# A fused gating layer and FFN on eight cores: kept weights, seven raw buffers for W1, columns at multiples of 16, and six more turns by transfers

### Which function is being tuned?

```python
# x: (2, 8192, 1024); nine gates, eight of them with shifted values
x = x + _layernorm(_L0_attn_ref(_layernorm(x), gate_W, value_W, gamma, beta))
x = x + _layernorm(_L0_ffn_ref(_layernorm(x), W1, b1, W2, b2, scale))

def _L0_attn_ref(x, gate_W, value_W, gamma, beta):
    v = einsum('bld,ed->ble', x, value_W)
    stacked = stack([v] + [roll(v, -s, axis=1) for s in (-32, -16, -4, -1, 1, 4, 16, 32)], axis=2)
    gates = sigmoid(einsum('bld,ed->ble', x, gate_W)).reshape(B, L, 9, D)
    out = sum(stacked * gates, axis=2)
    return layernorm(out) * gamma + beta

def _L0_ffn_ref(x, W1, b1, W2, b2, scale):
    lt = x[:, 1:17, :]; even, odd = lt[:, ::2, :], lt[:, 1::2, :]
    m1, m2 = ...            # outer products of even and odd rows, shaped like W1 and W2
    h = einsum('bsd,hd->bsh', x, W1) + scale * einsum('bsd,bhd->bsh', x, m1) + b1   # H = 4096
    h = gelu(h)
    return einsum('bsh,oh->bso', h, W2) + scale * einsum('bsh,boh->bso', h, m2) + b2
```

### What was edited?

The first block's ten weights get buffers of their own (wk) and are used again for groups 80 to 89, which load none. W1's blocks lie in w1t in the order in which they are made; their raw blocks use seven buffers in place of three, three loaded at group 71, four at group 91. In the first half a group's columns are divided as 352, 352, 336 (384, 384, 400 for the value) in place of three times 347 (390, 390, 388); a gate eviction there becomes two instructions. Accumulators 8 to 13 are split, turned and joined as 0 to 7 are; only 14 and 15 stay with TensorE. Their store writes whole rows, and the later load of S takes pieces of 512 bytes.

```diff
-GW = 1041
+GW = 1056
+W1_SEQ = [0, 1, 2, 3, 4, 5, 6, 0, 1, 2, 3, 4, 5, 6, 0, 1, 2, 3, 4, 5, 6, 0, 1, 2, 6, 0, 1, 2, 0, 1, 2, 0]
+def w1_prev(i):
+    return [k for k in range(i) if W1_SEQ[k] == W1_SEQ[i]][-1]
+def w1_due(n):
+    last = [max(w1_prev(k) for k in range(7, i + 1)) for i in range(7, 32)]
+    return [i + 7 for i, p in enumerate(last) if (p // 2 if p < 28 else p - 14) == n]
+def ring(g):
+    return g - 10 if g < 80 else g - 20
+def slot(g):
+    return (ring(g) + 9) % NW
...
+        wk = [at(f"wk{i}", 40960 + 2048 * i, [128, D], BF16) for i in range(10)]
+        R = [at(f"R{i}", 40960 + 4096 * i, [128, D], F32) for i in range(4)]
+        sp = [at("spa", 159744, [128, 2 * D], U16), at("spb", 57344, [128, 2 * D], U16)]
+        tp = [at("tpa", 192512, [128, 2 * D], U16), at("tpb", 61440, [128, 2 * D], U16)]
+        W1BUF = [HX[0], HX[1], HX[2]] + R
...
             def load_w1(i):
-                if i >= 3:
-                    e.wait_ge(s_w1u, i - 2)
-                e.dma_start(HX[i % 3][:, :], w1_d.ap()[i, :, :]).then_inc(s_w1s[i % 3], 16)
+                if 3 <= i < 7:
+                    e.wait_ge(s_gmm, 102 + 2 * (i - 3))
+                elif i >= 7:
+                    e.wait_ge(s_w1u, w1_prev(i) + 1)
+                b = W1_SEQ[i]
+                e.dma_start(W1BUF[b][:, :], w1_d.ap()[i, :, :]).then_inc(s_w1s[b], 16)
...
+                if g == 71:
+                    for i in range(3):
+                        load_w1(i)
+                if g == 91:
+                    for i in range(3, 7):
+                        load_w1(i)
                 for n, U in enumerate(W1_U):
-                    if g == ug(U) + 2 and U < 75:
-                        load_w1(2 * n + 3)
-                        load_w1(2 * n + 4)
+                    if g == ug(U) + 2 and U <= 76:
+                        for i in w1_due(n):
+                            load_w1(i)
...
-                    chunks = [(32, 347), (379, 347), (726, 347)]
+                    chunks = [(32, 352), (384, 352), (736, 336)]
...
-                for dgi in range(8, 15):
-                    if g == acc_group(dgi):
-                        fill_acc(dgi, 0)
-                        fill_acc(dgi, 1)
+                if g == acc_group(14):
+                    fill_acc(14, 0)
+                    fill_acc(14, 1)
...
-                for dgi in range(8):
+                for dgi in range(14):
                     if g in (acc_group(dgi), acc_group(dgi) + 1):
                         acc_split(dgi, g - acc_group(dgi))
                     if g in (acc_group(dgi) + 2, acc_group(dgi) + 3):
                         acc_turn(dgi, g - acc_group(dgi) - 2)
                     if g in (acc_group(dgi) + 5, acc_group(dgi) + 6):
                         acc_join(dgi, g - acc_group(dgi) - 5)
```

More of the change, by code:

```diff
@@ L92, in fill_table @@
     for g in range(NG):
-        for dgi in range(8, 15):
+        for dgi in (14,):
             if acc_group(dgi) == g:
@@ L112 @@
 F = fill_table()
-W2_SEQ = [12, 0, 1, 9, 10, 11, 4, 2, 3, 13, 7, 8, 5, 6, 0, 1, 9, 10, 11, 7, 8, 5, 6, 0, 1, 9, 10, 5, 6, 14, 1, 5]
+W2_SEQ = [12, 0, 1, 9, 10, 11, 3, 4, 2, 13, 7, 8, 5, 6, 0, 1, 9, 10, 11, 7, 8, 5, 6, 0, 1, 9, 10, 5, 6, 14, 1, 5]
 W2_SLOT = [3, 5, 7, 9, 1]
-W2_FREE = {3: 1, 16: 8, 20: 9, 28: 10}
+W2_FREE = {3: 1, 16: 9, 28: 10}
+W1_SEQ = [0, 1, 2, 3, 4, 5, 6, 0, 1, 2, 3, 4, 5, 6, 0, 1, 2, 3, 4, 5, 6, 0, 1, 2, 6, 0, 1, 2, 0, 1, 2, 0]
[8 more added lines that the diff above has]
+    return (ring(g) + 9) % NW
 def w2_prev(i):
@@ L164, in build_nc @@
         s_x = [sem(f"s_x_{i}") for i in range(4)]
+        s_wk = [sem(f"s_wk_{i}") for i in range(10)]
         s_w = [sem(f"s_w_{i}") for i in range(NW)]
@@ L206, in build_nc @@
         s_e = [sem(f"s_e_{i}") for i in range(2)]
-        s_w1s = [sem(f"s_w1s_{i}") for i in range(3)]
+        s_w1s = [sem(f"s_w1s_{i}") for i in range(7)]
         s_w1u = sem("s_w1u")
@@ L233, in build_nc @@
         v = [at(f"v{i}", 82944 + 4352 * i, [128, WB], F32) for i in range(2)]
-        gb = [at(f"gb{i}", 91648 + 8352 * i, [128, 2 * GW], F32) for i in range(2)]
+        gb = [at(f"gb{i}", 91648 + 8448 * i, [128, 2 * GW], F32) for i in range(2)]
         wb = [at(f"wb{i}", 108544 + 2048 * i, [128, D], BF16) for i in range(NW)]
@@ L248, in build_nc @@
         bet_b = at("bet_b", 184320, [128, D], F32)
-        spu = at("spu", 159744, [128, 2 * D], U16)
-        tpu = at("tpu", 192512, [128, 2 * D], U16)
+        sp = [at("spa", 159744, [128, 2 * D], U16), at("spb", 57344, [128, 2 * D], U16)]
+        tp = [at("tpa", 192512, [128, 2 * D], U16), at("tpb", 61440, [128, 2 * D], U16)]
         def halves(t, lh):
@@ L316, in store_an @@
             def store_an(dgi):
-                if dgi < 8:
+                if dgi < 14:
                     e.wait_ge(s_ai, 2 * dgi + 2)
@@ L320, in store_an @@
                     e.wait_ge(s_te, F["acc", dgi, 1] + 1)
[L321 to L324, removed]
+                if dgi < 8:
+                    e.dma_start(_ap(an_d, dgi * 128, [[D, 128], [128 * D, 8], [1, 128]]),
+                                _ap(an[dgi % 2], 0, [[D, 128], [128, 8], [1, 128]])
+                                ).then_inc(s_st[dgi % 2], 16)
+                else:
+                    e.dma_start(_ap(an_d, dgi * 128 * D, [[D, 128], [1, D]]),
+                                an[dgi % 2][:, :]).then_inc(s_st[dgi % 2], 16)
             def load_ca(i):
@@ L346, in load_ca @@
                         e.wait_ge(s_st[1], 128)
-                e.dma_start(S[ca_of(j)][:, :], an_d.ap()[i * 128:(i + 1) * 128, :]).then_inc(s_ca[i % 2], 16)
+                if i < 8:
+                    e.dma_start(S[ca_of(j)][:, :],
+                                an_d.ap()[i * 128:(i + 1) * 128, :]).then_inc(s_ca[i % 2], 16)
+                else:
+                    e.dma_start(_ap(S[ca_of(j)], 0, [[D, 128], [128, 8], [1, 128]]),
+                                _ap(an_d, 8 * 128 * D + (i - 8) * 128, [[D, 128], [128 * D, 8], [1, 128]])
+                                ).then_inc(s_ca[i % 2], 16)
             def load_cx(i):
@@ L443, in sync_prog @@
                 for dgi in range(15):
-                    if g == acc_group(dgi) + (7 if dgi < 8 else 1):
+                    if g == acc_group(dgi) + (7 if dgi < 14 else 1):
                         store_an(dgi)
@@ L447, in sync_prog @@
                     load_ca(0)
+                if g == 71:
+                    for i in range(3):
+                        load_w1(i)
                 if g == 85:
                     load_cx(0)
-                    for i in range(3):
+                if g == 91:
+                    for i in range(3, 7):
                         load_w1(i)
@@ L490, in sync_prog @@
                 if g == 153:
-                    load_w1(29)
-                    load_w1(30)
                     load_ca(4)
@@ L496, in sync_prog @@
                 if g == 155:
-                    load_w1(31)
                     load_w2(4)
@@ L579, in load_w @@
             def load_w(g):
-                if g >= NW:
-                    e.wait_ge(s_gmm, g - NW + 21)
-                e.dma_start(wb[g % NW][:, :], wg_d.ap()[g % 80, :, :]).then_inc(s_w[g % NW], 16)
+                if g < 10:
+                    e.dma_start(wk[g][:, :], wg_d.ap()[g, :, :]).then_inc(s_wk[g], 16)
+                    return
+                if 90 <= g <= 100:
+                    e.wait_ge(s_gmm, g + 5)
+                elif g > 10:
+                    e.wait_ge(s_gmm, g + 10)
+                e.dma_start(wb[slot(g)][:, :], wg_d.ap()[g % 80, :, :]).then_inc(s_w[slot(g)], 16)
             def r1(j):
@@ L636, in pool_prog @@
             for p in range(NG):
-                if p + 10 < NG:
+                if p + 10 < 80 or 100 < p + 10 < NG:
                     load_w(p + 10)
+                if 90 <= p + 15 <= 100:
+                    load_w(p + 15)
                 if p == 20:
@@ L751, in early_group @@
                 for ko in range(KO):
-                    t = e.matmul(G[kk][:, a - c0:b - c0], wb[kk][:, ko * 128:(ko + 1) * 128],
+                    t = e.matmul(G[kk][:, a - c0:b - c0], wk[kk][:, ko * 128:(ko + 1) * 128],
                                  y1A[:, ko * WA + a:ko * WA + b], start=(ko == 0), stop=(ko == KO - 1))
@@ L759, in first_group @@
                 if ps == 0:
-                    e.wait_ge(s_w[kk], 16)
+                    e.wait_ge(s_wk[kk], 16)
                 if kk == 0:
@@ L765, in first_group @@
                 for ko in range(KO):
-                    t = e.matmul(G[n % 2][:, 0:b - a], wb[kk][:, ko * 128:(ko + 1) * 128],
+                    t = e.matmul(G[n % 2][:, 0:b - a], wk[kk][:, ko * 128:(ko + 1) * 128],
                                  y1A[:, ko * WA + a:ko * WA + b], start=(ko == 0), stop=(ko == KO - 1))
@@ L773, in group @@
                 if kk == 0:
-                    chunks = [(0, 390), (390, 390), (780, 388)] if half == 0 else \
```

(54 more changed lines are left out.)

### What does the profiler show before the change?

The page is one execution under the profiler, slowest core; times in us unless marked ns, Lnnn a source line. Parts: engine busy times, 40 slices in busy tenths (PEclk is TensorE's granted clock), DMA queues, the critical chain, the costliest instruction groups (busy, mean ns, idle before and its releaser), DMA issues.

```text
span 1069.6 us, 15659 instructions; the slowest of 8 cores (1055.1 to 1069.6 us)
## 1 busy us (share of the span) xinstructions
PE 1030.7 (96%) x5464; PEld 530.1 (50%) x5464; DVE 642.6 (60%) x700; ACT 379.8 (36%) x482; POOL 269.9 (25%) x437
## 2 busy tenths in 40 slices
PE   3999999999999999989898999999999999999997
PEld 2566666666664444444343444444444444444444
DVE  3747555755665899695969899665453454320033
ACT  4634444535443453332332344103420243023200
POOL 5333223312211454340523100321320122110010
PEclk9999999999999999999999999999999999999999
DMA  9698999986999789799695769455332234210012
GB/s 213 146 180 138 129 114 148 119 126 96 122 107 186 125 142 182 184 191 220 151 238 159 240 196 342 156 150 185 115 123 79 99 99 119 79 60 21 1 59 79
DMA packets 106765, 150.19 MB, mean 140 GB/s; under 512 B 48120, under 2 KB 64504, under 8 KB 106688
## 3 DMA queue, kind: packets, MB, share of 16 engines
q0 software_dynamic: 23040, 41.95, 29.1%
q1 hardware_dynamic: 41408, 96.74, 28.7%
q10 hardware_dynamic: 42240, 10.49, 8.3%
HBM read 155.36 MB, written 25.26 MB: 169 GB/s over the span
## 4 chain that ended last, share of the span: by engine, by line
PE 73%; DMA 10%; DVE 8%; issue 4%; POOL 3%; ACT 1%; SPq 0%; DVEq 0%; ACTq 0%; POOLq 0%
PE G L784 30%; PE Hp L836 20%; PE Op L864 20%; DMA y2T<-Sb 6%; DMA HX<-w 3%; DVE gb L959 2%; DVE acc L968 1%; PE G L766 1%; DMA xs<-xin 1%; POOL chs L559 1%; POOL chs L570 1%; DVE w1t L1026 1%; DVE bnb L903 1%; POOL chs L563 1%; DVE bnb L904 1%
## 5 line engine op out<-in xcount | busy, mean ns | idle before, releaser
L784 PE MATMUL G<-y1B,wb 128*128 128x512 bf16 x1280 | 280.1, 380 | 9.9 <-ACT gb L1331 7.1
L784 PE MATMUL G<-y1A,wb 128*128 128x347 bf16 (+1 forms) x1680 | 253.7, 313 | 0.0
L836 PE MATMUL Hp<-y2T,w1t 128*128 128x512 bf16 x1024 | 222.5, 379 | 0.0
L864 PE MATMUL Op<-w2t,h 128*128 128x512 bf16 x992 | 214.8, 379 | 0.0
L784 PEld LDWEIGHTS G<-y1A,wb 128*128 128x128 bf16 x1680 | 163.5, 97 | 90.0
L784 PEld LDWEIGHTS G<-y1B,wb 128*128 128x128 bf16 x1280 | 125.1, 98 | 161.2 <-issue 14.7
L959 DVE TENSOR_TENSOR gb<-gb,v 128x2048 f32<-128x2048 f32 x60 | 137.3, 2288 | 85.3 <-ACT gb L1328 73.1
L836 PEld LDWEIGHTS Hp<-y2T,w1t 128*128 128x128 bf16 x1024 | 100.0, 98 | 120.9 <-issue 1.3
L968 DVE TENSOR_TENSOR acc<-acc,gb 128x1024 f32<-128x1024 f32 (+1 forms) x120 | 149.7, 1248 | 16.6 <-DVE gb L959 5.5
L864 PEld LDWEIGHTS Op<-w2t,h 128*128 128x128 bf16 x992 | 97.1, 98 | 117.0
L582 POOL DMA_DIRECT2D wb<-wg x160 | 88.0, 552 | 253.7 <-PE G L784 241.9
(11 more groups left out here) (109 smaller groups left out, 653.4 us busy)
## 6 DMA issues: line engine op xcount, KB each, us to landing
wb<-wg POOLq DMA_DIRECT2D x160, 256.0 KB, 7.8
HX<-w SPq DMA_DIRECT2D x36, 512.0 KB, 8.3
xs<-xin SPq DMA_DIRECT2D x17, 512.0 KB, 7.2
an_d<-an SPq DMA_DIRECT2D x16, 512.0 KB, 5.9
S<-xo SPq DMA_DIRECT2D x16, 512.0 KB, 4.2
S<-an_d SPq DMA_DIRECT2D x16, 512.0 KB, 4.6
x_d<-S SPq DMA_DIRECT2D x16, 512.0 KB, 3.0
S<-x_d SPq DMA_DIRECT2D x16, 512.0 KB, 3.2
```

The costliest lines, as they stand in the source:

```text
L784: t = e.matmul(G[g % 2][:, b * 512:b * 512 + n], wb[g % NW][:, ko * 128:(ko + 1) * 128], src[:, ko * w + c:ko * w + c + n], start=(ko == 0 ...
L836: t = e.matmul(Hp[m % 3][:, :], w1t[:, ko * H + mg * 128:ko * H + (mg + 1) * 128], y2T[b % 2][:, ko * 512:(ko + 1) * 512], start=(ko == 0) ...
L864: t = e.matmul(Op[i % 2][:, oh * 512:(oh + 1) * 512], h[:, ko * 512 + sub * 128:ko * 512 + (sub + 1) * 128], _ap(w2t, oh * 16384 + ko % 8 ...
```

### How long did it take before?

| what | before |
|---|---|
| time, median of 3 (us) | 1065.4 (1065.02 to 1068.04) |
| profiled execution: time, span of its slowest core (us) | 1071.18, 1069.6 |
| TensorE busy (us, share of the span) | 1030.7, 96% |
| VectorE busy | 642.6, 60% |
| ScalarE busy | 379.8, 36% |
| GpSimd busy | 269.9, 25% |
| chain that ended last | PE 73%, DMA 10%, DVE 8%, issue 4% |

### What was predicted before the run?

TensorE was taken to bound the kernel nearly everywhere, VectorE setting the pace in the gating layer's second half. Gains of 8, 6.4 and 2 to 3 us (about 17) less 7 us gave about 10 us less: 1055 us, between 1042 and 1071.

### Faster or slower?

Run time went up by 1.9%.

The changed kernel takes 1092.3 us (median of 4 runs, 1084.39 to 1109.32) beside 1066.72 us for the kernel before on the same chip. The ratio is 1.0191 (95% interval 1.0142 to 1.0239): 1.4 to 2.4% slower, where 1055 us was forecast. The ratio leaves out runs in which one die was disturbed, so it isn't the quotient of the two medians.

A forecast was written before the change was run, and what follows sets the result against it.

The forecast's parts named there:

- TensorE idles in the second half because VectorE waits for raw W1 blocks; seven buffers end that, worth 8 us: Second half of the gating layer: loading seven raw W1 buffers ahead removes 8 of TensorE's 11.5 us of idle time.
- Even column cuts are worth 2 to 3 us: First half's long matmul stretch: at most 8 us are overhead, of which even column cuts give back 2 to 3 us.
- the W1 term: Second half of the gating layer: the 8 us gain from ending VectorE's waits for raw W1 blocks.
- Six accumulators leave TensorE, worth 6.4 us: Second half: 48 of 64 accumulator transposes leave TensorE, saving 6.4 us.
- ScalarE's waits for the turns cost 7 us over six accumulators: Second half: where accumulator and y2T turns coincide, ScalarE waits beyond what two G buffers cover; 7 us taken back.
- The strongest way to the other side: every join waits 5 us beyond the buffers, 30 us in all, 1078 us: Second half: six joins' waits cost 30 us against 17 gained, giving 1078 us; slower by over 0.3% had chance 0.20.

### Why was the prediction wrong?

The main cause of the 1.9% loss (1092.3 us) is that six accumulators of the second half are turned by transposing transfers instead of by TensorE. On the slowest core these land 17.2 us (median) after issue amid the loads of weights and W1; ScalarE, which issues them, copies out what they turned (the join) and evicts TensorE's products, all in order, is held and evicts nothing, and TensorE waited 34.9 us for it. With these turns alone undone the kernel took 1056.51 us, 1.2% less than before; with them added to the kernel before it took 1099.81 us, 2.7% more; with the turns in but the weight loads beside them left out it took 1054.47 us (one run).

- *TensorE idles in the second half because VectorE waits for raw W1 blocks; seven buffers end that, worth 8 us.* Right as far as shown. The waits (32.3 us) are gone after the change, and with the turns undone TensorE idled 0.2 us before its gate products on the slowest core, where it had been 9.9 us, and 0.3 us before its transposes of accumulators, where it had been 2.9. No run tells the seven buffers from the kept weights, which take ten weight loads out of the same half.
- *Even column cuts are worth 2 to 3 us.* Right in kind, a little small: the same 1,760 matmuls took 267.21 in place of 270.85 us, 3.6 us, of which about 0.2 us is that a gate group now has 1,040 columns and had 3 x 347 = 1,041. With the W1 term that makes 10 to 11 us forecast; with the turns undone the kernel is 12.9 us faster (1 - 0.9879 of 1066.72; 8.0 to 17.8 by the interval).
- *Six accumulators leave TensorE, worth 6.4 us.* Right as busy time (6.8 us less in the records, of which four are missing), but paid for several times over by the next step.
- *ScalarE's waits for the turns cost 7 us over six accumulators.* This is the step that failed. Against the kernel with the turns undone the cost was 34.6 us of idle TensorE plus 5.6 us of products at a lower granted clock, on the slowest core. Two things were wrong in it. The landing time was taken to be 7.0 us, as in the first half, except where an accumulator's turn meets a turn of y2T (the FFN's input, turned on the same queue), for which the trace before had shown 20.2 us. But the slow figure belonged to the stretch with its weight loads, not to the meeting of two turns: the accumulators' turns took 17.2 us and those of y2T 11.3 us (medians, slowest core), and in the kernel before a turn of y2T alone on its queue had taken 21.2 us. And the wait was placed at the join alone. On the slowest core ScalarE also stood 34.0 us in issuing, against 27.2 us at the joins (on five of the eight cores the joins took more): a transposing transfer behind one in flight held its sequencer up to 16.40 us. Moving the joins 10 us later cut the joins' wait to 6.3 us, and the time stayed at 1091.97 us, as issuing now took 54.7 us.
- *The strongest way to the other side: every join waits 5 us beyond the buffers, 30 us in all, 1078 us.* The wait at the joins was named, the wait in issuing was not; the price stood below the 40.2 us that came (34.6 + 5.6), and the range (to 1071 us) left even that out.

Why do these transfers suffer more than others from the traffic? From 366 to 620 us a weight load of the same size landed in 10.2 us (median), a turn in 17.2. The twelve added turns brought 54,912 - 42,240 = 12,672 packets, 1,056 for each 262 KB; a weight load has 144 (23,040 packets in 160 loads). The page "DMA: Bandwidth & Descriptors" of the Trainium skill (section "Queues, rings and completion order") says that each DMA engine takes turns between the queues that have work, a packet at a time. By that rule, if the profile's packets are the page's and spread evenly over the 16 engines, a turn has 66 packets on each (an estimate: 1,056 / 16) and waits up to 66 times behind the others' larger packets; it should be quick once the others are silent. The runs agree with that last point: 17.2 us with the weights' queue at work, 4.5 us without it. The turn-taking itself no trace here shows, so this reason is argued.

### What carries over to other kernels?

Before work is moved from a busy engine to a transposing transfer, read the landing time of that kind of transfer in the very stretch where it will run, not where it runs now: 7 us in one half was 17 us in the other. Count the issuing engine as part of the transfer's cost: here ScalarE, which also evicts PSUM, stood 34.0 us in issuing, and giving the turns 10 us more to land didn't free it. And take a composite change apart: here the parts other than the turns were worth 1.2%, hidden under a loss of about 3%.

### What did the runs show of the hardware that was not expected?

A stop of TensorE costs more than its length. The windows of the changed kernel around the wait of 12.37 us at 425 to 438 us (busy times by engine; the granted clock is the third number from the end):

```profile
430.00:437.00 7.00, 0.00 (x0) 0.00 (x0) 0.00 (x0) 1.72 (x3) 0.00 (x0) 0.50 0.68 103
437.00:441.00 4.00, 3.24 (x8) 1.20 (x9) 2.29 (x3) 1.54 (x2) 0.00 (x0) 0.50 0.68 201
...
445.00:454.00 9.00, 9.00 (x43) 4.08 (x42) 5.60 (x4) 4.01 (x5) 2.06 (x4) 1.00 0.60 87
```

The clock is at its lower level (0.50, 1.2 GHz) from 430 us on, while TensorE stands, and stays there after work resumes: in 437 to 441 us 8 products are recorded, where 43 follow in the 9 us from 445 us at the full clock. The 64 products after the stop took 16.01 us, against 13.99 us for 64 in the kernel before. The 11.09 us stop at 502 to 513 us ended the same way, with 0.50 from 513 to 517 us.

The other surprise is that issuing a transposing transfer can occupy an engine's sequencer for 16.40 us. What exactly it waits for there (room in the queue, or something of the transfer ahead) no run here settles; only that it came with slow transfers in flight, and didn't come where the transfers landed in 4.5 us.
